# Fewer, whole loads at the start, and new instruction orders in head and tail, in a two-layer transformer kernel

### What is the reference?

```python
x = x + tanh(g_xattn[0]) * wkv(time_decay, time_first, k=layernorm(x), v=ctx)   # a scan over the 128 tokens
x = x + tanh(g_ffn[0])   * ffn0(layernorm(x))     # Hadamard-rotated gated FFN
x = x + tanh(g_xattn[1]) * attention(layernorm(x), keys=ctx, values=ctx, mask)  # softmax over 128
x = x + tanh(g_ffn[1])   * moe(layernorm(x))      # 8 experts of rank 64, the best one per token

def ffn0(x):        # fwht: normalized Walsh-Hadamard transform over the last axis
    x = fwht(x * SU_ug) / 64
    up = x @ W_up.T * (Wscale_ug[:1024] * 64);  gate = x @ W_gate.T * (Wscale_ug[1024:] * 64)
    x = fwht(silu(gate) * up * SU_dp) / 64
    return x @ W_down.T * (Wscale_dp * 64)

def moe(x):
    prob = softmax(x @ Wg.T);  e = argmax(prob)
    return (x @ A[e].T) @ Bw[e].T * 4 * prob[e]
```

### What does the change do?

The gate and up weights are each loaded in one transfer instead of two, so that all that reads them waits for the whole. SyncE now also issues v of group 0 and the Hadamard matrix, ahead of the weights; ScalarE keeps the vector table, now first, and the identity. Beside this the order of the calls in the head and the tail is changed on all engines, with the step lists that count them; the loop bodies are the same.

```diff
         def _(sp):
             sp.dma_start(x_all[:, 0:GW], x_tok[:, 0:GW]).then_inc(x0_in, 16)
-            for c in range(2):
-                sp.dma_start(raw_gate[:, :, c * 512:(c + 1) * 512], w_gate_t[:, :, c * 512:(c + 1) * 512])\
-                    .then_inc(gate_in[c], 16)
-            for c in range(2):
-                sp.dma_start(raw_up[:, :, c * 512:(c + 1) * 512], w_up_t[:, :, c * 512:(c + 1) * 512])\
-                    .then_inc(up_in[c], 16)
+            sp.dma_start(v_all[:, 0:GW], ctx_chan[:, 0:GW]).then_inc(v0_in, 16)
+            sp.dma_start(had[:, :], hadamard).then_inc(had_in, 16)
+            sp.dma_start(raw_gate[:, :, :], w_gate_t).then_inc(gate_in, 16)
+            sp.dma_start(raw_up[:, :, :], w_up_t).then_inc(up_in, 16)
             sp.dma_start(raw_down[:, :, :], w_down_t).then_inc(down_in, 16)
...
 # ScalarE
-            act.dma_start(had[:, :], hadamard).then_inc(had_in, 16)
+            act.dma_start(vec[:, :], vecs).then_inc(vec_in, 16)
             act.dma_start(ident[:, :], ident_in).then_inc(ident_arrived, 16)
-            act.dma_start(vec[:, :], vecs).then_inc(vec_in, 16)
-            act.dma_start(v_all[:, 0:GW], ctx_chan[:, 0:GW]).then_inc(v0_in, 16)
...
             norm1(0)
-            row_diagonal()
             exps2(0)
             exps1(0)
             weight_squares(1, 0)
-            weight_squares(0, 0)
             weight_squares(1, 1)
-            weight_squares(0, 1)
             down_squares(0)
             down_squares(1)
+            weight_squares(0, 0)
+            weight_squares(0, 1)
+            row_diagonal()
             norm2(0)
...
 # GpSimd
             wkv_denominator(0)
+            wkv_numerator(0)
             columns(0)
-            wkv_numerator(0)
             wkv_quotient(0)
-            column_root(1)
             columns(1)
             columns(2)
+            column_root(1)
             root2(0)
+            column_root(0)
             columns(3)
-            column_root(0)
             butterfly(1, 0)
             root1(1)
+            butterfly(1, 1)
             down_norm_root()
-            butterfly(1, 1)
...
 # VectorE
             var1(0)
+            setup_vectors()
             shift1(0)
             setup_rows()
-            setup_vectors()
             setup_decay()
...
 # TensorE, head
             prep(1)
+            column_sums(1)
             prep(2)
             prep(3)
-            column_sums(1)
-            prep(4)
             y_transposed(0)
             column_sums(0)
+            prep(4)
             down_cross()
             prep(5)
...
 # TensorE, tail
             output_first(5, 0, 0)
             n4_transposed(6)
-            output_first(5, 0, 1)
             logits(6)
             ranks(6, 1)
             n3_transposed(7)
+            choice(6)
             score_masks(7)
-            choice(6)
-            output_first(5, 1, 0)
-            output_first(5, 1, 1)
+            output_first(5, 0, 1)
             scores(7)
             mask(6, 0)
             ranks(6, 0)
             weights_transposed(7)
             mask(6, 1)
+            output_first(5, 1, 0)
+            output_first(5, 1, 1)
             readout(7)
```

More of the change, by code:

```diff
@@ L83 @@
     ("ffn_pe", 1): "nT gate0 up0 gate1 gate2 up1 gate3 up2 up3 down",
[1 row of a table removed]
     ("ffn_act", 0): "hi tanh0 tanh1 tanh2 tanh3 tanh4 tanh5 hhi0 hhi1 hhi2 tanh6 tanh7 hhi3",
     ("ffn_act", 1): "hi tanh0 tanh1 tanh2 tanh3 hhi0 tanh4 tanh5 hhi1 tanh6 tanh7 hhi2 hhi3",
[1 row of a table removed]
[1 row of a table added]
     ("ffn_dve", 0): "lo z0 h0 z1 h1 z2 h2 z3 h3 x2",
     ("ffn_dve", 1): "lo z0 h0 z1 h1 z2 h2 z3 h3 x2",
[1 row of a table removed]
     ("ffn_pool", 0): "hlo0 hlo2 hlo1 hlo3",
[1 row of a table removed]
     ("moe_pe", 6): "nT logits h1 ohT mask0 h0 mask1",
[2 rows of a table removed]
[2 rows of a table added]
     ("moe_dve", 5): "lo lmax diff ranked rtop onehot hm0 hm1 rsum rinv coef",
-    ("moe_dve", 6): "lo lmax diff ranked rtop onehot hm1 hm0 mlo1 mlo0 rsum rinv coef",
+    ("moe_dve", 6): "lo lmax diff ranked rtop onehot hm1 hm0 mlo0 mlo1 rsum rinv coef",
     ("moe_dve", 7): "lo lmax diff ranked rtop onehot hm0 hm1 mlo0 rsum rinv coef mlo1",
@@ L251, in flamingo_kernel @@
         ident_arrived, had_in = sem("ident_arrived"), sem("had_in")
-        up_in, gate_in = [sem(f"up_in{k}") for k in range(2)], [sem(f"gate_in{k}") for k in range(2)]
+        up_in, gate_in = sem("up_in"), sem("gate_in")
         down_in, next_in = sem("down_in"), sem("next_in")
@@ L445, in weight_pair @@
             def weight_pair(w, part):
-                pool.wait_ge((up_in, gate_in)[w][1], 16)
+                pool.wait_ge((up_in, gate_in)[w], 16)
                 raw = (raw_up, raw_gate)[w]
@@ L530, in _ @@
             wkv_weighted(1)
+            hidden_low(0, 0)
             wkv_denominator(1)
-            hidden_low(0, 0)
-            setup_mask()
             wkv_numerator(1)
@@ L536, in _ @@
             hidden_low(0, 1)
-            setup_ident()
             wkv_quotient(1)
             hidden_low(0, 3)
-            setup_expand()
             root2(1)
+            moe_norm_root()
             root1(2)
-            moe_norm_root()
+            setup_mask()
+            setup_ident()
             root3(0)
             wkv_weighted(2)
+            setup_expand()
             wkv_denominator(2)
+            hidden_low(1, 0)
             experts_low(0)
-            hidden_low(1, 0)
             wkv_numerator(2)
@@ L573, in _ @@
             root3(6)
-            hidden_low(7, 1)
             hidden_low(7, 0)
             mask_low(5, 1)
+            hidden_low(7, 1)
             hidden_low(7, 2)
@@ L650, in weight_squares @@
                 raw, arrived, done = ((raw_up, up_in, up_squared), (raw_gate, gate_in, gate_squared))[w]
-                act.wait_ge(arrived[c], 16)
+                act.wait_ge(arrived, 16)
                 squares(squared[:, w, c, :, :], raw[:, :, c * 512:(c + 1) * 512], done)
@@ L804, in _ @@
             gate_units()
+            tanh(0, 0)
+            norm1(1)
             prep_hi(5)
-            norm1(1)
             prep_hi(6)
-            tanh(0, 0)
             exps2(1)
+            tanh(0, 1)
             exps1(1)
-            tanh(0, 1)
+            tanh(0, 2)
+            a_squares()
             prep_hi(7)
+            hidden_high(0, 0)
             down_rows()
[L814 to L817, removed]
             hidden_high(0, 1)
             down_high(0)
+            b_squares()
+            down_high(1)
             hidden_high(0, 2)
-            down_high(1)
             down_high(2)
+            wg_squares()
             tanh(0, 3)
@@ L825, in _ @@
             hidden_high(0, 3)
-            wg_squares()
             norm2(1)
@@ L834, in _ @@
             experts_scaled(0)
+            tanh(1, 1)
+            hidden_high(1, 0)
             experts_high(0)
+            queries(0)
             experts_scaled(1)
-            tanh(1, 1)
-            queries(0)
-            hidden_high(1, 0)
+            experts_scaled(2)
+            experts_high(1)
             tanh(1, 2)
+            hidden_high(1, 1)
             probabilities(0)
-            hidden_high(1, 1)
             tanh(1, 3)
-            experts_high(1)
-            experts_scaled(2)
             weights_copy(0)
             hidden_high(1, 2)
+            hidden_high(1, 3)
             experts_high(2)
-            hidden_high(1, 3)
             norm4(0)
@@ L884, in _ @@
             tanh(7, 0)
-            mask_high(5, 0)
             norm3(6)
             tanh(7, 1)
+            hidden_high(7, 1)
+            queries(6)
+            tanh(7, 2)
+            hidden_high(7, 0)
+            mask_high(5, 0)
             mask_high(5, 1)
[L889 to L892, removed]
             tanh(7, 3)
@@ L900, in _ @@
             norm3(7)
-            choice_exps(6)
             queries(7)
             choice_copy(6)
+            ranks_copy(6, 1)
             probabilities(7)
-            ranks_copy(6, 1)
+            choice_exps(6)
             weights_copy(7)
@@ L911, in _ @@
             n4_high(7)
+            choice_copy(7)
             ranks_copy(7, 0)
+            ranks_copy(7, 1)
             choice_exps(7)
-            choice_copy(7)
-            ranks_copy(7, 1)
             mask_high(7, 0)
@@ L1088, in weight_pair @@
             def weight_pair(w, part):
-                dve.wait_ge((up_in, gate_in)[w][1], 16)
+                dve.wait_ge((up_in, gate_in)[w], 16)
                 raw = (raw_up, raw_gate)[w]
@@ L1328, in _ @@
             shift2(0)
+            row_scales(1)
             stats1(1)
-            row_scales(1)
             aggr1(1)
+            down_norm()
             var1(1)
-            down_norm()
             prep_low(0)
@@ L1337, in _ @@
             row_scales(0)
-            shift1(1)
             prep_low(2)
             prep_low(3)
+            shift1(1)
             prep_low(4)
+            product_z(0, 0)
+            prep_low(5)
```

(68 more changed lines are left out.)

### What does the profiler show before the change?

One profiled execution on the slowest core, in us unless ns is written; L12 is line 12 of the kernel. 1 busy time (PEld: TensorE's weight loads), 2 busy tenths in 40 slices (PEclk: granted clock), 3 DMA queues, 4 the chain that ended last, 5 costly groups with the idle time before them and its releaser, 6 DMA issues.

```text
span 262.1 us, 6172 instructions
## 1 busy us (share of the span) xinstructions
PE 239.4 (91%) x2022; PEld 199.3 (76%) x2022; DVE 211.2 (81%) x547; ACT 156.1 (60%) x347; POOL 138.9 (53%) x137
## 2 busy tenths in 40 slices
PE   0596999979999999999999999999999999998684
PEld 0343676758987998899889988998899888987473
DVE  1588999977987997899789978997899785754855
ACT  1670886548945972697269726872587355724531
POOL 5178997835982594249514951495149611651100
PEclk9999999998999999999999999999999999999999
DMA  6999500000000000100010001000100010000011
GB/s 190 376 426 419 248 4 0 0 3 1 3 0 4 0 1 3 41 0 0 0 40 0 0 0 40 0 0 0 40 0 0 0 40 3 0 3 0 12 71 40
DMA packets 4576, 13.14 MB, mean 50 GB/s; under 512 B 713, under 2 KB 1353, under 8 KB 4050
## 3 DMA queue, kind: packets, MB, share of 16 engines
q1 hardware_dynamic: 3986, 12.36, 12.2%
q10 hardware_dynamic: 576, 0.61, 0.7%
HBM read 10.87 MB, written 2.10 MB: 49 GB/s over the span
## 4 chain that ended last, share of the span: by engine, by line
PE 86%; DVE 6%; DMA 2%; ACT 2%; issue 1%; ACTq 0%; POOL 0%; DVEq 0%
PE gate_p L1527 24%; PE up_p L1527 16%; PE down_p L1660 14%; PE up_p L1761 6%; PE tp_a L1521 3%; PE mix_p L1712 3%; PE mix_p L1728 3%; PE tp_b L1521 3%; DMA vec<-vecs 2%; PE gate_p L1576 2%; PE tp_b L1576 1%; PE up_p L1576 1%; ACT n L592 1%; PE tp_a L1542 1%; DVE st L927 1%
## 5 line engine op out<-in xcount | busy, mean ns | idle before, releaser
L592 ACT ACTIVATE n<-x_all,shift,rstd 128x256 f32 (+1 forms) x64 | 35.1, 599 | 52.7 <-DVE shift L956 37.9
L378 POOL TENSOR_TENSOR rstd<-var,neg_half 128x2 f32<-128x2 f32 x32 | 22.4, 700 | 73.8 <-DVE var L944 68.6
L1527 PE MATMUL gate_p<-n2h,gate_h 128*128 128x256 f16 x384 | 47.5, 277 | 0.0
L1660 PE MATMUL down_p<-down_h,h_h 128*128 128x256 f16 x384 | 46.8, 273 | 0.0
L1527 PE MATMUL up_p<-n2h,up_h 128*128 128x256 f16 x384 | 45.9, 273 | 0.0
L495 POOL TENSOR_TENSOR h_h<-h_f,h_h 128x512 f16<-128x512 f32 x32 | 36.8, 1160 | 12.1 <-ACT h_h L733 12.0
L1527 PEld LDWEIGHTS gate_p<-n2h,gate_h 128*128 128x128 f16 x384 | 38.1, 99 | 6.1 <-DVE n2h L1204 0.7
L1527 PEld LDWEIGHTS up_p<-n2h,up_h 128*128 128x128 f16 x384 | 37.7, 98 | 5.3 <-issue 1.1
L1660 PEld LDWEIGHTS down_p<-down_h,h_h 128*128 128x128 f16 x384 | 37.0, 98 | 5.6 <-DVE down_h L1156 0.2
L927 DVE BATCH_NORM_STATS2 st<-x_all 128x6 f32 (+1 forms) x64 | 24.1, 418 | 7.3 <-DMA x_all<-x_tok 4.4
L746 ACT ACTIVATE tanh_g<-gate_p,small 128x256 f32<-128x256 f32 x64 | 26.5, 470 | 2.3 <-PE gate_p L1527 2.3
(11 more groups left out here) (209 smaller groups left out, 420.8 us busy)
## 6 DMA issues: line engine op xcount, KB each, us to landing
c_all<-ctx_tok SPq DMA_DIRECT2D x1, 2048.0 KB, 21.3
out_tok<-x_all SPq DMA_DIRECT2D x7, 256.0 KB, 2.0
x_all<-x_tok SPq DMA_DIRECT2D x1, 1536.0 KB, 13.9
v_all<-ctx_chan SPq DMA_DIRECT2D x1, 1536.0 KB, 17.1
raw_gate<-w_gate_t SPq DMA_DIRECT2D x2, 512.0 KB, 7.9
raw_up<-w_up_t SPq DMA_DIRECT2D x2, 512.0 KB, 9.6
raw_down<-w_down_t SPq DMA_DIRECT2D x1, 1024.0 KB, 11.5
x_all<-x_tok SPq DMA_DIRECT2D x2, 256.0 KB, 6.6
```

Source lines behind the costliest of these rows:

```text
L378: nc.gpsimd.tensor_tensor(dst, src, exponent, ALU.pow).then_inc(done, 1)
L592: nc.scalar.activation(dst[:, b, :], xg(g, b), ACT.Identity, bias=shift[k][:, b:b + 1], scale=rstd[k][:, b:b + 1])\
L1527: o = nc.tensor.matmul(dst, lhs(a), rhs(b), start=first and n == 0, stop=last and n == 2)
L1660: o = nc.tensor.matmul(down_p[:, b * D:(b + 1) * D], h_h[a][:, m, b * T:(b + 1) * T], down_h[w][:, m, :], start=a == w == m == 0, stop=(a, ...
```

### How fast was the old version?

| | before |
|---|---|
| median of 3 runs | 263.45 us |
| profiled execution | 263.94 us |
| its span | 262.1 us |
| TensorE matmuls busy | 239.4 us (91%) |
| VectorE busy | 211.2 us (81%) |
| ScalarE busy | 156.1 us (60%) |
| GpSimd busy | 138.9 us (53%) |
| chain that ended last | PE 86%, DVE 6%, DMA 2%, ACT 2% |
| granted TensorE clock, mean | 0.993 |

### What was expected?

TensorE was taken to set the end, its matmuls being almost the whole chain of waits. From 263.45 us, less 2.5 (head), plus 0.1, less 0.3 (tail), the sum gave about 260.8 us, range 258.0 to 264.0.

### What happened to the run time?

The kernel now needs 1.4% less time.

| | after |
|---|---|
| median of 6 runs | 260.24 us (260.05 to 261.71) |
| before, all 6 runs beside it | 263.69 us (262.8 to 266.1) |
| ratio | 0.986, 95% interval 0.981 to 0.990 |
| profiled execution, its span | 260.05 us, 258.3 us |
| TensorE matmuls busy | 238.3 us (92%) |

What follows compares the result with a forecast made beforehand.

Steps and rivals of the forecast that it cites:

- The vector table lands near 5 us and the norm starts about 1.2 us earlier: Head, ScalarE: the table, landing at 7.68 us before, lands near 5 as first load; first norm about 1.2 us earlier.
- y is ready near 18.9 us, about when TensorE comes to it: Head: y goes before prep(4), its transposes near 18.9 us instead of 21.42, with early preps still at 5.16 us for 8.
- The chain from there to the cross sums keeps its 3.9 us: Head, from y to the down-weight cross sums: still 3.9 us, so they start at 22.8 instead of 25.29, gaining 2.5 us.
- The whole gate load lands about 9.3 us, and costs 0 to 0.3 us: Head: whole gate weights, behind v and Hadamard, land about 9.3 us as TensorE reaches them; cost 0 to 0.3 us.
- From 26 to 55 us TensorE is full, so it carries this on: Behind the head: TensorE is full from 26 to 55 us, so the head's 2.5 us gain is carried on.
- The tail: 0.3 us: Tail: group 5's output products move into gaps, the hole before group 6's products hangs on VectorE's additions; gain 0.3 us.

### Why was the prediction right, and which term it missed?

**The main cause.** The change took 3.45 us off the median (263.69 to 260.24 us; ratio 0.986, interval 0.981 to 0.990). The two profiled executions show 2.2 us of work saved: the cross sums of the down weights start at 23.25 us instead of 25.29 (2.04 us), 0.12 us of that are lost by 56 us, and the tail gives 0.25 us. The cause in the head is loads and order together: y, the output of group 0's wkv stage, is ready earlier, and TensorE now takes it before the fifth chunk of Hadamard products (prep), which fills the idle 2.56 us behind. With the new loads alone the cross sums came at 24.99 us and the time did not move (ratio 0.999, 0.995 to 1.004); with the new orders alone they came at 24.62 us, and the kernel took 262.54 us; with the loads and only the few moves that bring y ahead of the fifth prep chunk they came at 23.12 us, and the kernel took 260.34 us. The old head varies: with only the tail changed its cross sums came at 25.00 us, from where the head gains 1.75 us. The rest, somewhat over a microsecond, goes with TensorE's clock, below.

**"The vector table lands near 5 us and the norm starts about 1.2 us earlier": right.** As the first load of ScalarE's queue it took 3.7 us instead of 6.0, and the first norm started at 6.84 us instead of 8.14, 1.3 us earlier. In two other profiles with the old loads the table took 5.2 and 5.7 us, so the 6.0 us was at the slow end.

**"y is ready near 18.9 us, about when TensorE comes to it": right for y, short for TensorE.** GpSimd finished y at 18.78 us. TensorE reached the transposes at 19.23 us. It started the preps at 9.57 us, where the wait for the whole gate load (0.40 us) ended. The first eight matmuls ran at a slow rate and took 5.52 us (the eight after them 3.60), against the 5.16 us of before that the forecast had put in. This is the term that was mis-sized: the head gained 2.04 us and not 2.5. It is no constant: over the nine profiles the eight took 4.63 to 5.83 us. With the new head and the old tail they took 4.91 us; there TensorE waited 0.66 us for y, and the cross sums came at 23.04 us. So quicker matmuls would, by that profile, have given about 0.2 us more, and then y sets the time.

**"The chain from there to the cross sums keeps its 3.9 us": right.** The chain from the transposes of y to the cross sums took 3.86 us (19.39 to 23.25), and the fifth prep chunk filled the hole: the wait fell from 2.56 to 0.85 us.

**"The whole gate load lands about 9.3 us, and costs 0 to 0.3 us": nearly right.** Its data was there at 9.43 us and TensorE waited 0.40 us. The Trainium skill (DMA: Bandwidth & Descriptors, section "Bandwidth") advises batching loads to 1 MiB or more for at least 75% of the peak rate. What the trace shows is 7.3 us to landing for 1,024 KB, with v and the Hadamard matrix ahead of it, against a median of 7.9 us for the two 512 KB halves. Over all profiles it is 6.8 to 7.3 us whole and 7.3 to 7.9 us in halves, but what is issued ahead of it changed too, so what the size alone does is not shown. The whole load is now what the head's chain begins with.

**"From 26 to 55 us TensorE is full, so it carries this on": right.** Of 2.04 us at the cross sums 1.92 were left at the transposes for the first norm of group 2, near 56 us.

**"The tail: 0.3 us": right in size.** The last addition was 3.88 us earlier where the products behind the tail's long wait were 3.63 us earlier, 0.25 us. A wait of 0.31 us for a low half of group 6's products is gone, since VectorE now makes first the half that TensorE uses first. With that one exchange put back the wait was back. The forecast had named another reason, group 5's products moved into gaps, so that the size was right is partly luck.

**What the sum left out: the clock.** Behind a wait of 1.75 us near 56 us the kernel before was granted 0.50 of the clock (1.2 GHz instead of 2.4) from 59 to 61 us in its profiled execution, and 12 matmuls took 2.77 us; the changed kernel has the same wait, kept the full clock in its profiled execution, and they took 1.47 us. The logits of group 0 were 3.61 us earlier where the transposes before them were 1.92 us earlier: 1.7 us. The Trainium skill (TensorE: Matmul & The Clock Gate, Part 1) says that the clock has these two levels only, and that the number of slow matmuls at a kernel's start differs between runs of one kernel. On the levels this case agrees: whole stretches were granted 0.50 or 1.00. Here it differs in the middle too: one and the same kernel before had, by its mean clock, one fall in 33 of 65 executions, two in 26 and none or nearly none in 6. The changed kernel had none in four of its six and one in two. Compared at one fall each, the medians are 263.44 and 261.65 us, 1.8 us apart; the rest of the 3.45 us is that the median execution had most likely one fall before, and none after. The forecast of 260.8 us started from 263.45 us, a time that goes with one fall, and so kept that fall: with one fall the changed kernel took 261.58 and 261.71 us, 0.8 to 0.9 us above the forecast. That the median came out 0.6 us below it instead is the clock, which the sum did not have. The range took this in; the closeness is in part luck.

**What was tried for the clock, and stays open.** The clock can fall behind both long waits, near 56 and near 247 us, at a cost of 1.7 us in the first and 1.5 to 1.6 us in the second place (from transposes to logits 3.62 us with the fall and 2.02 us without). It did not fall behind the longer one of 2.56 us ahead of the cross sums, in any of the three profiles of the old head. The tail's new order is not the reason for fewer falls: put alone on the kernel before, 8 of 12 executions fell twice. It goes with the head: 40 of 87 executions of kernels with the old orders in the head fell twice, 2 of 42 with the new. Whether that is the order itself or the time at which the waits then come is not shown. The changed kernel with six squares on ScalarE that nothing reads, put in to hold y back, got a fall in a new place, behind a 2.0 us wait for y, and so says nothing on it. Open too is a part of the times: the kernel before took 262.69 to 263.6 us even in its six executions with a mean clock of 0.999, 2.4 us or more above the changed kernel at full clock, where the traces account for 2.2 us.

### What carries over to other kernels?

An earlier start is worth only what the order behind it can pass on: look up the first engine that is full after it, and move the work it does ahead of the critical item into the hole behind. A load made whole can become the head of the chain, so work out when its last byte lands against when the engine arrives. And where TensorE has waits of some 2 us, look at the granted clock of the stretch behind each in several executions before calling a difference of 1 to 2 us the work of a change.

### What did the runs show of the hardware that was not expected?

A TensorE wait of 1.75 us was enough for the clock to fall to half behind it, and not every time: behind the same wait near 56 us the clock was at 0.50 in six of the nine profiles and full in three, and the mean clocks of 65 executions of one kernel differ likewise. A wait of 2.01 us for y did it as well. A longer one, 2.56 us ahead of the cross sums, did not in any of three profiles, nor did waits of 0.94 us and 0.85 us in the same part of the head: the length of a wait alone did not tell. Each fall traced behind the two long waits cost 1.5 to 1.7 us. The slow rate of the first eight prep matmuls (5.16 us, where the next eight took 3.60) stands in stretches with a granted clock of 1.00, so that column did not show it. Issued first on ScalarE's queue the 145 KB table landed in 3.6 to 4.0 us over six profiles; issued third, behind 128 and 64 KB, in 5.2 to 6.0 us over three.
